# Attention scheduling in a decoder layer: the projections' saves, the z transposes and the statistics of x in other steps

## The chip, the cores and the metric

One core of a Trainium2 chip runs the whole program. The metric is the device time of one execution in microseconds; less is better.

## The reference

A decoder layer on x of shape (8, 512, 512): self-attention, a retention-like cross-attention on a context, and a gated feed-forward part, each followed by a residual sum and a layer norm. The change touches the self-attention alone:

```python
kv = _ln(x, kvn_w, kvn_b) @ kv_w + kv_b          # 16 heads of 32
q = (_ln(x, qn_w, qn_b) @ q_w + q_b).reshape(b, c, HEAD, HD).transpose(0, 2, 1, 3)
q = _rotary(q, x, rh_w, rh_b)                     # radius per row from x @ rh_w
k = _rotary(k, x, rh_w, rh_b)
qn = _ln(q, ln_w, ln_b)
kn = _ln(k, ln_w, ln_b)
scores = jnp.einsum('bhqd,bhkd->bhqk', qn, kn) / np.sqrt(HD)
attn = jax.nn.softmax(scores, axis=-1)
a = jnp.einsum('bhqk,bhkd->bhqd', attn, v)
return a.transpose(0, 2, 1, 3).reshape(b, c, dims) @ out_w + out_b
```

Everything is float32.

## The kernel before

The three parts run one after the other, each as a block with one instruction stream per engine; semaphores alone order the engines against each other. In the attention part the work is cut into units: unit U = 4b + g is batch b and head group g (4 heads of 32). There are 32 units. A loop covers most batches, and `unit(b, g, left, more)` is written once for every engine. Inside a unit each engine walks 16 steps, `for i in range(T * HG)`, and tables of step numbers at the top of the file (lines 31 to 43) say at which i each piece of work stands in its queue. Each queue is executed strictly in the order written. So a table entry fixes not only when a piece may run but also what runs ahead of it.

The pipeline is three units deep. While unit U computes its key scores, exponentials and weighted sums, the engines also do, for later units:

- U + 1: `query_scores` m = 0 to 15 on TensorE (two banks in turn, so score m waits for `row_max` m - 2), `row_max` m on VectorE, then `transpose_max` on TensorE and `save_max` on ScalarE (the row maxima as extra rows of `stack`).
- U + 2: the per-head layer norm. VectorE `head_mean` (reads what POOL's `rotate` wrote), POOL `centre`, ScalarE `square`, VectorE `head_var`, POOL `head_norm`, TensorE `turn_heads`, ScalarE `turn_high`, VectorE `turn_low`, and SyncE's 24 transfers of `regroup` into `stack`.
- U + 3: the projection. TensorE's `project_item` m = 0 to 15 (row tile t = m // 4, slice k = m % 4, three matmuls of 384 columns each, lines 697 to 699), VectorE's `save_qkv` t (lines 428 and 430: PSUM plus bias into `a_qk` and `a_v`), then POOL's `rotate`.

`project_item` takes the bank `bank_t[t % one]` with one = 1 at g = 0 and one = 2 else; the first item of a tile waits for the save that frees its bank:

```python
                    if t < one:
                        pe.wait_ge(nTlo_done, 2 * (U + 1) + t + 1)
                    else:
                        pe.wait_ge(qkv_saved, T * (U + 3) + t + 1 - one)
```

`normalise` (lines 472 and 474) divides the weighted sums of a finished unit in four column slices: slices 0 and 1 at the end of the unit (i = 15), 2 and 3 at i = 0 and 1 of the next; `attn_low` follows.

At g = 0 two more pieces come in. `project_out` (lines 753 to 755) is the output projection of the batch before, four times 12 matmuls of 512 columns, each followed by `add_out` on VectorE. And z, the normalised x of the next batch, is transposed: `x_norm` on ScalarE, `transpose_z` t (line 690) on TensorE into the key-score banks, `z_high` t (line 599) on ScalarE, `z_low` t (line 420) on VectorE. `transpose_z` t with t >= 2 waits for `z_low` t - 2, and the first projection of the next unit waits for all four. At g = 2 and g = 3 VectorE gathers the statistics of the x after that: `x_stats` t (lines 380 and 381) for four row tiles, then `x_final`, POOL's `x_rstd`, and `x_shift`.

Of the kernel before, what the change touches and what calls it, by code (L numbers as in the profile page):

```python
# [23 lines left out]
G = 4  # L24
# [5 lines left out]

KS_DONE = tuple(min(4 * (i + 1) // 3, T * HG) for i in range(16))
QS_DONE = tuple(min(max(4 * (i - 1) // 3, 0), T * HG) for i in range(16))
PROJECT_DONE = (4, 8, 9, 10, 12, 14, 15, 16, 16, 16, 16, 16, 16, 16, 16, 16)
WEIGH_AT = (5, 7, 10, 13)
TURN_AT, SAVE_AFTER = ((8, 11), (8, 10)), ((0, 1, 4, 7), (0, 1, 4, 7))
OUT_AT, ADD_AFTER = (4, 5, 7, 9), (4, 6, 8, 10)
Z_AT, Z_HIGH_AT, Z_LOW_AFTER = (12, 12, 13, 13), (13, 13, 14, 14), (13, 13, 14, 14)
MAX_AT, SAVE_MAX_AT = 14, 14
X_NORM_AT, STATS_AFTER, FINAL_AFTER, SHIFT_AFTER = (6, 7, 8, 9), (5, 7), 9, 4
MEAN_AFTER, VAR_AFTER, SQUARE_AT = (0, 1), (3, 4), (1, 2)  # L40
TURN_HIGH_AT, TURN_LOW_AFTER = ((9, 12), (9, 11)), ((10, 13), (10, 12))
NORM_AFTER, ATTN_HIGH_AT, ATTN_LOW_AFTER = (15, 15, 0, 1), 2, 3
# [49 lines left out]
def attention_phase(nc, x, x1, w):  # L92
# [6 lines left out]
    with ctx:  # L99
# [264 lines left out]
        def _(dve):  # L364
# [58 lines left out]
            def save_qkv(U, g, t, bank):  # L423
                dve.wait_ge(qkv_done, T * U + t + 1)
                if t == 0:
                    if counts(U):
                        dve.wait_ge(turned, 2 * U)
                nc.vector.tensor_tensor(qk[:, t].rearrange("p h i -> p (h i)"), bank[:, 0:2 * GQ],
                                        qkv_bias[:, g, 0:2 * GQ], ALU.add)
                nc.vector.tensor_tensor(v[:, g, t, :], bank[:, 2 * GQ:3 * GQ],  # L430
                                        qkv_bias[:, g, 2 * GQ:3 * GQ], ALU.add).then_inc(qkv_saved, 1)
# [60 lines left out]
            def unit(b, g, left, more):  # L492
                U = G * b + g
                for i in range(T * HG):
                    if left >= 1:
                        for m in within(QS_DONE, i):
                            row_max(U + 1, m)
                    if left >= 3 and i in SAVE_AFTER[g > 0]:
                        t = SAVE_AFTER[g > 0].index(i)
                        save_qkv(U + 3, (g + 3) % G, t, bank_t[0 if g == 0 else t % 2])  # L500
                    for c in range(T):
                        if i == NORM_AFTER[c] and i < 8 and counts(U):
                            normalise(U - 1, c)
                    if i == ATTN_LOW_AFTER and counts(U):
                        attn_low(U - 1, (g - 1) % G)
                    for s in range(2):
                        if left >= 2 and i == MEAN_AFTER[s]:
                            head_mean(U + 2, s)
                        if left >= 2 and i == VAR_AFTER[s]:
                            head_var(U + 2, s, g == 2)  # L510
                    for s in range(2):
                        if left >= 2 and i == TURN_LOW_AFTER[g > 0][s]:
                            turn_low(U + 2, s, bank_t[s])
                    if g >= 2 and more and i in STATS_AFTER:
                        x_stats(b + 2, 2 * (g - 2) + STATS_AFTER.index(i))
                    if g == 3 and more and i == FINAL_AFTER:
                        x_final(b + 2)
                    if g == 0 and left == 4 and counts(b) and i == SHIFT_AFTER:
                        x_shift(b + 1)
                    for t in range(T):  # L520
                        if g == 0 and counts(b) and i == ADD_AFTER[t]:
                            add_out(b - 1, t, bank_t[1])
                        if g == 0 and left == 4 and i == Z_LOW_AFTER[t]:
                            z_low(b + 1, t)
                    for c in range(T):
                        if i == NORM_AFTER[c] and i >= 8:
                            normalise(U, c)
# [60 lines left out]
        def _(act):  # L588
# [46 lines left out]
            def unit(b, g, left, more):  # L635
                U = G * b + g
                for i in range(T * HG):
                    for m in within(KS_DONE, i):
                        exps(U, m)
                    if i == ATTN_HIGH_AT and counts(U):  # L640
                        attn_hi(U - 1, (g - 1) % G)
                    for s in range(2):
                        if left >= 2 and i == SQUARE_AT[s]:
                            square(U + 2, s)
                        if left >= 2 and i == TURN_HIGH_AT[g > 0][s]:
                            turn_high(U + 2, s, bank_t[s])
                    for t in range(T):
                        if g == 0 and left == 4 and i == X_NORM_AT[t]:
                            x_norm(b + 1, t)
                        if g == 0 and left == 4 and i == Z_HIGH_AT[t]:  # L650
                            z_high(b + 1, t)
                    if i == SAVE_MAX_AT and left >= 1:
                        save_max(U + 1, (g + 1) % 2)

            act.wait_ge(load, 16 * len(loads))
            for t in range(T):
# [1262 lines left out]
```

## Time and profile before

| | |
|---|---|
| time, median of 3 runs | 2309.47 us (2306.86 to 2310.85) |
| time of the profiled execution | 2309.47 us |
| its span | 2307.4 us |
| TensorE matmul busy | 1935.2 us (84%) |
| TensorE weight load busy | 1378.8 us (60%) |
| VectorE busy | 1549.8 us (67%) |
| ScalarE busy | 913.7 us (40%) |
| POOL busy | 954.9 us (41%) |

The attention part takes the first 1202 us of the span. Matmuls overlap each other in the profile (a matmul of 384 columns is shown as 0.34 us long and the next starts 0.18 us after it), so durations don't add up; starts are the better measure. An idle time in brackets counts from the end shown for the instruction before.

Engines by name: PE is TensorE's matmuls, PEld its weight loads, DVE is VectorE, ACT is ScalarE, POOL is GpSimd.

### The profile page before, as it was taken

The numbers are of one execution on the slowest core, as the hardware profiler recorded it, in microseconds if no ns is written. First come the engines' busy times: TensorE is split into PE (matmuls) and PEld (weight loads), VectorE is DVE, ScalarE is ACT, GpSimd is POOL, SyncE is SP. The second block draws the span as 40 slices with busy tenths as digits, with TensorE's granted clock in tenths as the row PEclk, the third lists the DMA queues.
The fourth block names the chain that finished last, engine by engine and source line by source line (L and its number), as shares of the span: only waits on it lengthen the run. The fifth ranks groups of instructions, "written<-read, shape, count | busy, mean of one in ns | idle before, by whom it ended". The sixth has DMA issues, their size and how long they took to land. (4 is left out here: it accounts for less than half of the span.)

```text
span 2307.4 us, 30224 instructions
## 1 busy us (share of the span) xinstructions
PE 1935.2 (84%) x9560; PEld 1378.8 (60%) x9560; DVE 1549.8 (67%) x2942; ACT 913.7 (40%) x1532; POOL 954.9 (41%) x849
## 2 busy tenths in 40 slices
PE   4589999999999999999866999999858877788862
PEld 4455655556565565656335888888746656666641
DVE  4558678686767868676627666666445676776765
ACT  2044444444444444443422222222125565555653
POOL 1667767575775767577302222222102111222121
PEclk9689999999999999999787999999979998998985
DMA  4122132222213222222313111111030122012111
GB/s 134 28 65 78 48 94 55 84 52 69 80 42 109 50 86 55 58 69 48 92 41 146 55 55 55 55 55 55 37 114 19 55 74 74 33 40 73 55 37 55
DMA packets 90746, 148.67 MB, mean 64 GB/s; under 512 B 16560, under 2 KB 19632, under 8 KB 90672
## 3 DMA queue, kind: packets, MB, share of 16 engines
q1 hardware_dynamic: 90672, 147.76, 21.5%
q8 instruction: 37, 0.61, 0.1%
q14 instruction: 37, 0.30, 0.0%
HBM read 63.82 MB, written 33.55 MB: 42 GB/s over the span
## 5 line engine op out<-in xcount | busy, mean ns | idle before, releaser
L464 DVE TENSOR_REDUCE a_neg_max<-a_max 128x1 f32<-128x512 f32 x512 | 338.2, 687 | 216.5 <-PE a_max L720 212.6
L626 ACT ACTIVATE a_probs<-a_exp 128x512 f32<-128x512 f32 x512 | 290.3, 594 | 480.0 <-PE a_exp L735 474.8
L720 PE MATMUL a_max<-a_stack 96*128 96x512 f32 x512 | 236.0, 479 | 38.7 <-DVE a_neg_max L464 32.0
L1477 POOL TENSOR_TENSOR f_mixed<-f_tw,f_beta 128x512 f32<-128x512 f32 x64 | 96.1, 1521 | 348.7 <-DVE f_beta L1576 175.6
L311 POOL TENSOR_TENSOR a_rstd<-a_rstd,a_minus_half 128x16 f32<-128x16 f32 x64 | 191.8, 2996 | 71.2 <-DVE a_rstd L449 71.2
L735 PE MATMUL a_exp<-a_stack 100*128 100x512 f32 x512 | 197.6, 428 | 25.2 <-ACT a_probs L626 19.3
L697 PE MATMUL a_t<-a_w_hi,a_zT_hi 128*128 128x384 f32 x512 | 188.7, 369 | 32.4 <-DVE a_v L430 24.4
L720 PEld LDWEIGHTS a_max<-a_stack 96*128 96x128 f32 x512 | 100.1, 197 | 163.3 <-DVE a_neg_max L464 100.2
L699 PE MATMUL a_t<-a_w_hi,a_zT_lo 128*128 128x384 f32 x512 | 184.8, 361 | 0.0
L698 PE MATMUL a_t<-a_w_lo,a_zT_hi 128*128 128x384 f32 x512 | 184.3, 360 | 0.0
L1027 POOL TENSOR_TENSOR r_part<-r_part 128x512 f32<-128x512 f32 x32 | 45.8, 1432 | 315.3 <-DVE r_part L1074 315.3
L1747 PE MATMUL f_l<-f_h_hi,f_w_hi 128*128 128x512 f32 x240 | 110.6, 461 | 74.1 <-DVE f_h_lo L1490 73.5
L305 POOL TENSOR_TENSOR a_n<-a_n,a_mean 128x512 f32<-128x512 f32 x64 | 67.1, 1048 | 178.6 <-DVE a_mean L438 178.4
L746 PE MATMUL a_o<-a_probs,a_v 128*32 128x512 f32 x1024 | 139.0, 615 | 0.9 <-ACT a_probs L626 0.9
L472 DVE RECIPROCAL a_inverse<-a_sum 128x128 f32<-128x128 f32 x128 | 122.0, 953 | 21.5 <-PE a_sum L746 18.0
L746 PE MATMUL a_sum<-a_probs,a_ones 128*32 128x512 f32 x1024 | 135.9, 603 | 0.0
L735 PEld LDWEIGHTS a_exp<-a_stack 100*128 100x128 f32 x512 | 103.1, 203 | 53.7 <-ACT a_probs L626 31.4
L697 PEld LDWEIGHTS a_t<-a_w_hi,a_zT_hi 128*128 128x128 f32 x512 | 104.7, 205 | 44.5 <-DVE a_v L430 31.6
L1490 DVE TENSOR_TENSOR f_h_lo<-f_full,f_h_hi 128x512 fp32r<-128x512 f32 x104 | 70.4, 690 | 79.2 <-ACT f_h_hi L1655 78.4
L1149 ACT ACTIVATE r_kq_hi<-r_part 128x512 fp32r<-128x512 f32 x64 | 36.8, 623 | 218.8 <-POOL r_part L1028 218.8
L1747 PEld LDWEIGHTS f_l<-f_h_hi,f_w_hi 128*128 128x128 f32 x240 | 50.5, 210 | 107.2 <-DVE f_h_lo L1490 63.9
L1747 PE MATMUL f_w<-f_xT_hi,f_w_hi 128*128 128x512 f32 x256 | 104.6, 409 | 9.7 <-DVE f_xT_lo L1490 9.7
(239 smaller groups left out, 4906.0 us busy)
## 6 DMA issues: line engine op xcount, KB each, us to landing
a_stack<-a_nT_hi SPq DMA_DIRECT2D x512, 64.0 KB, 2.0
a_stack<-a_nT_lo SPq DMA_DIRECT2D x256, 64.0 KB, 2.0
a_z<-x SPq DMA_DIRECT2D x8, 1024.0 KB, 7.1
a_y<-x SPq DMA_DIRECT2D x8, 1024.0 KB, 5.3
x<-a_y SPq DMA_DIRECT2D x8, 1024.0 KB, 4.2
r_xn<-x SPq DMA_DIRECT2D x8, 1024.0 KB, 5.7
r_cn<-ctx SPq DMA_DIRECT2D x8, 1024.0 KB, 7.8
x<-r_xn SPq DMA_DIRECT2D x8, 1024.0 KB, 4.3
```

What stands on the lines that cost most here:

```text
L311: nc.gpsimd.tensor_tensor(rstd[:, c], rstd[:, c], minus_half[:, :], ALU.pow).then_inc(pool_step, 1)
L464: nc.vector.tensor_reduce(neg_max[:, t, ROW + h:ROW + h + 1], bank_max[i % 2][:, :], AX_X, ALU.max, negate=True).then_inc(max_done, 1)
L472: nc.vector.reciprocal(inverse[:, at], bank_sum[:, at]).then_inc(dve_step, 1)
L626: nc.scalar.activation(probs[:, kt % 2, h, :], bank_exp[i % 2][:, :], ACT.Exp, scale=float(1.0 / np.sqrt(np.float32(HD)))).then_inc(exp_do ...
L697: mm(bank, zT_hi[:, k, at], w_hi[:, k, g, :], start=k == 0, stop=False)
L698: mm(bank, zT_hi[:, k, at], w_lo[:, k, g, :], start=False, stop=False)
L699: last = mm(bank, zT_lo[:, k, at], w_hi[:, k, g, :], start=False, stop=k == K - 1)
L720: mm(bank_max[i % 2][:, :], stack[0:ROW, par, h, t * P:(t + 1) * P], stack[0:ROW, par, HG + h, :], start=True, stop=True).then_inc(score_d ...
L735: mm(bank_exp[i % 2][:, :], stack[0:ROW + HG, par, HG + h, kt * P:(kt + 1) * P], stack[0:ROW + HG, par, h, :], start=True, stop=True).then ...
L746: last = mm(bank[at, :], ones[:, :] if sums else v[:, g, kt, at], probs[:, kt % 2, h, :], start=kt == 0, stop=kt == T - 1, tile_position=( ...
L1477: nc.gpsimd.tensor_tensor(mixed[:, j % 2, :], tw[:, par, j, :], beta[:, :], ALU.mult).then_inc(product_done, 1)
L1747: mm(bank, a_hi, b_hi, start=first, stop=False)
```

## The change

The change only moves instructions in the queues of TensorE, VectorE and ScalarE; it adds and removes none.

- PROJECT_DONE: project items 6 and 7 go from i = 1 to i = 2, item 8 from i = 2 to i = 3.
- SAVE_AFTER: `save_qkv` t goes from i = 0, 1, 4, 7 to i = 1, 2, 4, 7 at g = 0 and to i = 2, 3, 5, 8 at g = 1 to 3. Within one i it now stands behind `normalise`, `attn_low`, `head_mean` and `head_var` instead of ahead of them.
- Z tables: `transpose_z` from i = 12, 12, 13, 13 to 12, 13, 14, 15; `z_high` and `z_low` from 13, 13, 14, 14 to 13, 14, 15, 15. On ScalarE `save_max` (i = 14) now stands ahead of `z_high`.
- Statistics: `x_stats` from two at g = 2 and two at g = 3 (i = 5, 7) to all four at g = 2 (i = 6, 9, 11, 13); `x_final` at g = 3 from i = 9 to i = 6; `x_shift` from g = 0, i = 4 of the next batch to g = 3, i = 13.

```diff
-PROJECT_DONE = (4, 8, 9, 10, 12, 14, 15, 16, 16, 16, 16, 16, 16, 16, 16, 16)
+PROJECT_DONE = (4, 6, 8, 10, 12, 14, 15, 16, 16, 16, 16, 16, 16, 16, 16, 16)
-TURN_AT, SAVE_AFTER = ((8, 11), (8, 10)), ((0, 1, 4, 7), (0, 1, 4, 7))
+TURN_AT, SAVE_AFTER = ((8, 11), (8, 10)), ((1, 2, 4, 7), (2, 3, 5, 8))
-Z_AT, Z_HIGH_AT, Z_LOW_AFTER = (12, 12, 13, 13), (13, 13, 14, 14), (13, 13, 14, 14)
+Z_AT, Z_HIGH_AT, Z_LOW_AFTER = (12, 13, 14, 15), (13, 14, 15, 15), (13, 14, 15, 15)
-X_NORM_AT, STATS_AFTER, FINAL_AFTER, SHIFT_AFTER = (6, 7, 8, 9), (5, 7), 9, 4
+X_NORM_AT, STATS_AFTER, FINAL_AFTER, SHIFT_AFTER = (6, 7, 8, 9), (6, 9, 11, 13), 6, 13
...
# VectorE's unit()
-                    if left >= 3 and i in SAVE_AFTER[g > 0]:
-                        t = SAVE_AFTER[g > 0].index(i)
-                        save_qkv(U + 3, (g + 3) % G, t, bank_t[0 if g == 0 else t % 2])
                     for c in range(T):
                         if i == NORM_AFTER[c] and i < 8 and counts(U):
                             normalise(U - 1, c)
...
                             head_var(U + 2, s, g == 2)
+                    if left >= 3 and i in SAVE_AFTER[g > 0]:
+                        t = SAVE_AFTER[g > 0].index(i)
+                        save_qkv(U + 3, (g + 3) % G, t, bank_t[0 if g == 0 else t % 2])
...
-                    if g >= 2 and more and i in STATS_AFTER:
-                        x_stats(b + 2, 2 * (g - 2) + STATS_AFTER.index(i))
+                    if g == 2 and more and i in STATS_AFTER:
+                        x_stats(b + 2, STATS_AFTER.index(i))
                     if g == 3 and more and i == FINAL_AFTER:
                         x_final(b + 2)
-                    if g == 0 and left == 4 and counts(b) and i == SHIFT_AFTER:
-                        x_shift(b + 1)
+                    if g == 3 and more and i == SHIFT_AFTER:
+                        x_shift(b + 2)
...
# ScalarE's unit()
+                    if i == SAVE_MAX_AT and left >= 1:
+                        save_max(U + 1, (g + 1) % 2)
                     for t in range(T):
                         if g == 0 and left == 4 and i == X_NORM_AT[t]:
                             x_norm(b + 1, t)
                         if g == 0 and left == 4 and i == Z_HIGH_AT[t]:
                             z_high(b + 1, t)
-                    if i == SAVE_MAX_AT and left >= 1:
-                        save_max(U + 1, (g + 1) % 2)
```

## Rows read from the trace of the kernel before

**Rows 1.** Windows, units g=0 to g=3: stretch, length, busy by engine, PEclk, DMA.

```profile
522.50:565.10 42.60, 40.18 (x221) 27.19 (x219) 25.91 (x51) 18.30 (x30) 26.45 (x26) 1.00 0.23 63
565.10:597.60 32.50, 28.97 (x157) 18.21 (x158) 23.84 (x46) 13.69 (x23) 21.15 (x20) 0.95 0.39 111
597.60:628.40 30.80, 29.02 (x158) 17.81 (x158) 25.68 (x51) 13.49 (x22) 21.45 (x20) 0.94 0.22 51
628.40:659.00 30.60, 28.89 (x157) 17.87 (x157) 26.62 (x60) 13.50 (x22) 23.21 (x21) 0.94 0.22 51
```

**Rows 2.** Waits of PE at g = 0: total us, times, longest.

```profile
PE a_t L697 <- DVE a_v L430: 1.3, 2, 1.1
...
PE a_max L720 <- DVE a_neg_max L464: 0.4, 1, 0.4
```

**Rows 3.** Timeline of DVE, head of g=0: start, us, instruction, [idle, releaser].

```profile
521.95 0.96 DVE L472 RECIPROCAL a_inverse<-a_sum 128x128 f32<-128x128 f32 x1 [0.15 <-PE a_sum L746]
...
523.28 0.96 DVE L472 RECIPROCAL a_inverse<-a_sum 128x128 f32<-128x128 f32 x1
...
525.42 0.42 DVE L428 TENSOR_TENSOR a_qk<-a_t,a_qkv_bias 128x256 f32<-128x256 f32 x1 [0.85 <-POOL a_n L297]
525.77 0.28 DVE L430 TENSOR_TENSOR a_v<-a_t,a_qkv_bias 128x128 f32<-128x128 f32 x1
...
527.40 0.69 DVE L436 TENSOR_REDUCE a_mean<-a_n 128x16 f32<-128x512 f32 x1 [0.16 <-DVE a_o L474]
528.12 0.17 DVE L438 TENSOR_SCALAR a_mean<-a_mean 128x16 f32<-128x16 f32 x1
```

**Rows 4.** Timeline of PE, head of g = 0.

```profile
524.54 0.49 PE L735 MATMUL a_exp<-a_stack 100*128 100x512 f32 x1
526.10 0.45 PE L697 MATMUL a_t<-a_w_hi,a_zT_hi 128*128 128x384 f32 x1 [1.07 <-DVE a_v L430]
...
534.10 0.40 PE L753 MATMUL a_t<-a_wo_hi,a_attnT_hi 128*128 128x512 f32 x1
```

**Rows 5.** Timeline of PE, ACT, DVE, tail of g = 0.

```profile
561.81 1.04 PE L746 MATMUL a_sum<-a_probs,a_ones 128*32 128x512 f32 x8
...
564.10 1.19 ACT L599 ACTIVATE a_zT_hi<-a_exp 128x512 fp32r<-128x512 f32 x2 [2.86 <-PE a_exp L690]
...
564.50 0.60 PE L726 MATMUL a_max<-a_ident,a_neg_max 128*100 128x128 f32 x4
564.73 1.29 DVE L420 TENSOR_TENSOR a_zT_lo<-a_exp,a_zT_hi 128x512 fp32r<-128x512 f32 x2 [0.85 <-ACT a_zT_hi L599]
565.32 1.87 ACT L617 ACTIVATE a_stack<-a_max 4x2048 fp32r<-4x2048 f32 x1
...
566.19 0.44 PE L697 MATMUL a_t<-a_w_hi,a_zT_hi 128*128 128x384 f32 x1 [1.09 <-DVE a_zT_lo L420]
```

**Rows 6.** Timeline of DVE, first saves of g=1 and g=3.

```profile
569.21 0.42 DVE L428 TENSOR_TENSOR a_qk<-a_t,a_qkv_bias 128x256 f32<-128x256 f32 x1 [0.67 <-PE a_t L699]
...
630.68 0.42 DVE L428 TENSOR_TENSOR a_qk<-a_t,a_qkv_bias 128x256 f32<-128x256 f32 x1 [0.24 <-PE a_t L699]
```

**Rows 7.** Timeline of DVE, late g=2 and start of g=3.

```profile
617.02 0.68 DVE L380 BATCH_NORM_STATS2 a_stats<-a_z 128x6 f32<-128x512 f32 x1
617.62 1.02 DVE L381 SCALAR_TENSOR_TENSOR a_inverse<-a_z,a_rh_w 128x512 f32<-128x512 f32 x1
...
623.95 1.40 DVE L464 TENSOR_REDUCE a_neg_max<-a_max 128x1 f32<-128x512 f32 x2 [1.62 <-PE a_max L720]
...
627.82 0.96 DVE L472 RECIPROCAL a_inverse<-a_sum 128x128 f32<-128x128 f32 x1
```

**Rows 8.** Timeline of PE, query_scores 15 at g = 2.

```profile
625.40 0.50 PE L720 MATMUL a_max<-a_stack 96*128 96x512 f32 x1 [0.20 <-DVE a_neg_max L464]
```

**Rows 9.** Timeline of PE, item 4 at g=0 of batch 0.

```profile
126.58 0.69 PE L697 MATMUL a_t<-a_w_hi,a_zT_hi 128*128 128x384 f32 x1 [3.45 <-DVE a_v L430]
```

**Rows 10.** Windows, columns as in group 1, right after that item's start.

```profile
126.60:130.00 3.40, 3.40 (x11) 3.40 (x12) 0.69 (x2) 0.00 (x0) 1.05 (x1) 0.50 0.41 96
```

## Prediction

> **What bounds the kernel now.** Only the attention phase is touched, so I read its steady part first. The windows view by unit comes first [rows 1]: a batch is four units, g = 0, 1, 2, 3, of 42.6, 32.5, 30.8 and 30.6 us, 136.5 us together, and TensorE is busy in 40.2, 29.0, 29.0 and 28.9 us of them. TensorE is therefore the nearest bound, with 9.4 us of idle per batch to win back. VectorE looks relaxed at 25.9, 23.8, 25.7 and 26.6 us, but its work is not spread evenly. The granted clock is 1.00 at g = 0 and 0.95 or 0.94 in the other three, so each of those loses about (1 - 0.945) x 30.7 = 1.7 us to a short stretch at 1.2 GHz.
>
> Then the waits, and the timelines of VectorE and TensorE at the head of a unit. When the last `weigh` of a unit ends, VectorE starts its normalisations at once, at 521.95 in the batch shown [rows 3], and stays busy, nearly without a gap, through four `normalise`, two `head_mean`, two `save_qkv`, `row_max` 0 to 2, `attn_low` and `head_var` 0. Only then can `query_scores` 4 go. From there TensorE is busy almost to the end of the unit. So a unit is a VectorE chain of about 11.5 us (the head) and then a TensorE chain. What matters in the head is which results TensorE waits for, and where in VectorE's queue they stand, since nothing in that queue overtakes.
>
> **Head of g = 0: `save_qkv` goes behind more work.** At g = 0 all four projections share one bank, so project item 4 (in i = 1) waits for `save_qkv` 0. Before, that save stands behind two normalisations and starts at 525.42, after 0.85 us of waiting for POOL; TensorE's item 4 starts at 526.10, after 1.07 us idle [rows 3, 4]. After, it stands in i = 1 behind normalisations 2 and 3 and both means. From the rows: a `normalise` every 1.33 us (521.95 to 523.28), a mean 0.89 us (527.40 to 528.29) and some 0.9 with the step to the next, a save 0.63 us (525.42 to 526.05) [rows 3]. Four, two and one of them: 5.3 + 1.8 + 0.6 = 7.7 us after 521.95, that is 529.65, and item 4 at 529.7: 3.6 us later. POOL's turning ends at 525.4 and is no longer waited for, as the second mean starts near 528.
>
> Part of this comes back. From item 4 to the first `project_out` TensorE now takes 8.0 us (526.10 to 534.10) [rows 4], with a wait of 1.3 - 1.1 = 0.2 us for a save and one of 0.4 us for `row_max` in it [rows 2]. Each such break also shows the end of a matmul that else overlaps the next, and counting starts instead of waits I get 6.5 us of work. A new break of some 0.4 us comes, because item 8 now needs `save_qkv` 1, which follows `row_max` 0 and items 6 and 7. So about 6.9 us instead of 8.0: the head costs 3.6 - 1.1 = 2.5 us (if the break is nothing 2.1, if nothing else comes back 3.6). After that TensorE has work up to the end of the unit, with nothing to hide the delay. Seven units (batches 1 to 7) x 2.5 = 17.5. In batch 0 there is nothing to normalise and the save waits for POOL anyway, so only one mean is added: 0.9. Sum **+18.4**.
>
> The idle stretch in front of item 4 grows from 1.1 to some 4.7 us. The trace has one such: in batch 0, item 4 comes after 3.45 us idle [rows 9], and the next 3.4 us are granted 0.50 with TensorE busy throughout [rows 10]. After the 1.1 us breaks of the steady batches the clock stays at 1.00 [rows 1]. Lost is half of 3.4 us, 1.7, if the fall lies wholly on work, and nothing if it lies on the idle stretch. I take half, 0.85 x 7 = **+6.0** (bounds 0 and 12).
>
> **Tail of g = 0: z and `save_max`.** Before, the four transposes of z are done by 564.5, z_high 2 and 3 (1.19 us for the two) end at 565.3, z_low 2 and 3 at 566.02, and the next unit's first projection starts at 566.19; `save_max` on ScalarE comes last, 565.32 to 567.19, where nothing waits for it [rows 5]. After, z 1 comes behind `weigh`, z 2 behind `transpose_max`, z 3 in i = 15, and `save_max` stands on ScalarE ahead of z_high 1. With one z transpose gone from in front, `weigh` ends near 562.6, z 1 and `transpose_max` (0.60 each) at 563.6. Then, one after the other: `save_max` 1.87 (565.5), z_high 1 0.6 (566.1), z_low 1 0.7 (566.8), z 3 0.6 (567.45), z_high 3 0.65 (568.1), z_low 3 0.7 (568.85), and the first projection at 569.0. That is 2.8 us later. VectorE's first normalisation in this i = 15 is behind z_low 3 too, so the head of g = 1 starts 2.8 us later as a whole. 7 batches x 2.8 = **+19.6** (bounds 1.9 and 3.5 each: without the 0.9 of handshakes, with one more). The idle stretches of TensorE here may lower the clock as well, but the start of g = 1 has TensorE waiting for VectorE in any case, so I take nothing for that; uncovered it would be 1.7 x 7 = 12.
>
> **Head of g = 1, 2, 3.** The same VectorE work in another order: the saves come one step later, and PROJECT_DONE moves items 6 to 8 one step with them. Before, save 0 comes so early that it waits for items 0 to 3: 0.67 us at g = 1, 0.24 at g = 3, and as much at g = 2 [rows 6]. After, there is always something to do: -(0.67 + 0.24 + 0.24) = -1.15 per batch, x 7 = **-8.1**. The other way round, item 8 now waits for save 0, at 4 x 1.33 + 1.8 + 0.65 (`row_max` 0) + 0.6 = 8.4 us from the start of the head, and items 8 to 11 with their scores need 3.1 us more: `query_scores` 4 at 11.5, against 11.4 by VectorE's own queue. A tie, so no more to be won. The means come 0.9 us earlier, and POOL and ScalarE with them, but `head_var` doesn't.
>
> **Statistics of x.** One `x_stats` is 1.6 us (617.02 to 618.64) [rows 7]. Two stood in g = 2 and two in g = 3, in i = 5 and 7, where VectorE idles behind TensorE. Now all four are in g = 2, in i = 6, 9, 11, 13. The first two fall into such idle time. The third stands between `row_max` 12 (starts 623.95) and 13, and `query_scores` 15 needs 13: 623.95 + 0.65 + 1.6 + 0.65 = 626.85 instead of 625.40 [rows 7, 8], 1.5 us late. Then `turn_low`, `row_max` 14 and 15 until 628.7, the fourth until 630.2, and only then the normalisations of g = 3, which now start at 627.82 [rows 7]: 2.4 us. In g = 3 VectorE is relieved by 3.3 us, but in idle time. Six batches x 2.4 = **+14.4** (bounds 0, if the fourth hides and the third finds slack, and 3.2, two whole ones). `x_final` in i = 6 and `x_shift` (0.16 us) in i = 13 lie beside waits: nothing; uncovered, 0.16 x 7 = 1.
>
> **Sum.** 18.4 + 6.0 + 19.6 - 8.1 + 14.4 = 50.3. The profiled execution took 2309.47 us, its span 2307.4, and it is the median of the runs: 2309.5 + 50.3 = **2359.8 us**.
>
> **The rivals.**
> 1. The clock stays up. The 18 short falls at g = 1, 2, 3 (six batches) come with the present lengths; with TensorE's waits gathered elsewhere they may not come: 18 x 1.7 = 31 us back, 2329. Against it: the wait in each head grows to about 2 us in one piece.
> 2. More falls of the clock. Each idle stretch of 4 us or so, at the head and at the tail of g = 0, is followed by 3.4 us at 1.2 GHz, and all of it lies on work: 1.7 instead of 0.85 at 7 heads, and 1.7 at 7 tails, 6 + 12 = 18 us more, 2377.8. For it: the one such stretch in the trace was followed by a fall [rows 9, 10]. Against it: at g = 1 VectorE's queue covers a slow TensorE. The Trainium skill speaks for this rival ("TensorE: Matmul & The Clock Gate", Part 1, on what is actually happening): slow is the default state, and only activity lifts it. By that rule no long idle stretch goes unpaid, and the sum is the 2377.8; the trace agrees in the one case that it has.
> 3. The statistics are hidden: without that term 2345.4.
> 4. The other side. TensorE, not VectorE's queue, sets the head of g = 1 to 3, and the earlier means free ScalarE and so the key scores. Then the idle of those units, 32.5 + 30.8 + 30.6 - 86.9 = 7.0 us [rows 1] less the 1.1 us behind z [rows 5], and the clock's 5.1 us could come back: 11.0 us per batch, against costs of 2.5 + 0.85 + 2.8 + 2.4 = 8.55. It decides once more than 8.55 of the 11 return; all of it gives -2.45 x 7 = -17, 2292. Against it: VectorE has no idle of over 0.3 us in the head of g = 2 and 3, and the saves stand before `query_scores` 4 in both orders.
> 5. The change moves nothing that matters: the delays at g = 0 find slack that I don't see, 2309.5.
>
> **Chances.** Forecast 0.50, rival 1 0.15, rival 2 0.15, rival 3 0.11, rival 4 0.05, rival 5 0.04. A measurement of this kernel tells apart about 0.2%, 4.6 us: faster 0.05, same 0.04, slower 0.91. The range takes in rivals 1 to 3 and the bounds of the terms: 2325 to 2385.
>
> **What would show it.** In the profile after: item 4 at g = 0 (L697) waiting for `a_v` by 4 to 5 us instead of 1.1; `a_zT_hi` on ScalarE behind the activation that writes `a_stack`, and L697 waiting for `a_zT_lo` by more than 1 us at the start of g = 1; unit g = 0 at 45 to 47 us from `transpose_max` to the next, g = 1 at 34 or more; `query_scores` 15 at g = 2 waiting 1.5 us. A granted clock below 1.00 at g = 0. I am wrong if z 3 doesn't wait for z_low 1 behind `save_max`, if the three later units shrink by over 2 us each, or if the clock there is 1.00.

## The result and the profile after

The changed kernel takes 2387.85 us (median of 4 runs, 2382.08 to 2388.36) beside 2310.16 us (2306.86 to 2311.92) for the kernel before: ratio 1.0333, 95% interval 1.0312 to 1.0352, 77.7 us slower. The direction was forecast; the size was 50.3 us, and the time lies 2.9 us above the range. The profiled execution has a span of 2385.8 us (before 2307.4). The attention part ends at 1276.9 us instead of 1201.5, so 75.4 of the 78.4 us are there.

One batch in the windows view, units g = 0 to 3 (columns as in [rows 1]):

```profile
552.50:597.90 45.40, 40.35 (x215) 28.26 (x214) 25.48 (x48) 16.63 (x27) 24.39 (x23) 0.92 0.21 57
597.90:634.00 36.10, 30.27 (x165) 19.69 (x164) 24.76 (x47) 15.29 (x25) 20.50 (x20) 0.91 0.36 102
634.00:666.20 32.20, 28.32 (x158) 18.11 (x157) 27.31 (x55) 13.51 (x22) 23.05 (x22) 0.95 0.22 51
666.20:699.10 32.90, 28.27 (x158) 18.06 (x157) 26.56 (x57) 13.50 (x22) 24.40 (x23) 0.95 0.20 46
```

Against [rows 1] the units are 2.8, 3.6, 1.4 and 2.3 us longer, and the granted clock, 1.00 at g = 0 before, is now 0.92 there and 0.91 at g = 1.

**Head of g = 0.** PE's waits in that unit, DVE's timeline at `save_qkv` 0, PE's from item 4 on, and the windows before and after the start of item 4:

```profile
PE a_t L697 <- DVE a_v L430: 5.0, 1, 5.0
```
```profile
559.13 0.17 DVE L438 TENSOR_SCALAR a_mean<-a_mean 128x16 f32<-128x16 f32 x1
559.34 0.42 DVE L428 TENSOR_TENSOR a_qk<-a_t,a_qkv_bias 128x256 f32<-128x256 f32 x1
559.68 0.28 DVE L430 TENSOR_TENSOR a_v<-a_t,a_qkv_bias 128x128 f32<-128x128 f32 x1
```
```profile
560.02 0.69 PE L697 MATMUL a_t<-a_w_hi,a_zT_hi 128*128 128x384 f32 x1 [4.99 <-DVE a_v L430]
560.51 0.52 PE L698 MATMUL a_t<-a_w_lo,a_zT_hi 128*128 128x384 f32 x1
...
568.33 0.40 PE L753 MATMUL a_t<-a_wo_hi,a_attnT_hi 128*128 128x512 f32 x1
```
```profile
556.80:560.20 3.40, 0.18 (x1) 0.18 (x2) 3.02 (x8) 0.00 (x0) 1.87 (x2) 0.50 0.46 107
560.20:563.60 3.40, 3.40 (x10) 3.21 (x11) 0.40 (x1) 0.83 (x2) 0.23 (x1) 0.50 0.45 105
563.60:567.00 3.40, 3.37 (x17) 2.81 (x17) 2.26 (x6) 2.56 (x6) 0.00 (x0) 1.00 0.41 96
```

Item 4 starts 7.5 us after the start of the unit, where 7.2 was forecast and 3.6 stood before [rows 4]. The clock is at 1.2 GHz from 556.8 to 563.6: one half lies on the wait, the other on 3.4 us in which TensorE is busy throughout and its matmuls start 0.32 us apart instead of 0.18. `save_qkv` 0 (559.34) now follows four normalisations and two means, with one gap of 0.18 us among them. So it is in batches 1, 3 and 4. In batches 2, 5 and 6 the fall starts only at item 4 and is 3.4 us long, all of it on work; the unit takes 45.3 us then and 45.4 or 45.5 in the others.

**Tail of g = 0.** Timeline of PE, ACT and DVE, answering to [rows 5]:

```profile
597.73 0.60 PE L690 MATMUL a_exp<-a_ident,a_z 128*128 128x128 f32 x4
597.93 1.87 ACT L617 ACTIVATE a_stack<-a_max 4x2048 fp32r<-4x2048 f32 x1 [2.97 <-PE a_max L726]
599.82 1.08 ACT L599 ACTIVATE a_zT_hi<-a_exp 128x512 fp32r<-128x512 f32 x2
600.45 1.29 DVE L420 TENSOR_TENSOR a_zT_lo<-a_exp,a_zT_hi 128x512 fp32r<-128x512 f32 x2 [3.45 <-ACT a_zT_hi L599]
601.27 1.11 PE L690 MATMUL a_exp<-a_ident,a_z 128*128 128x128 f32 x4 [2.94 <-DVE a_zT_lo L420]
602.42 0.60 ACT L599 ACTIVATE a_zT_hi<-a_exp 128x512 fp32r<-128x512 f32 x1 [1.51 <-PE a_exp L690]
603.05 0.69 DVE L420 TENSOR_TENSOR a_zT_lo<-a_exp,a_zT_hi 128x512 fp32r<-128x512 f32 x1 [1.31 <-ACT a_zT_hi L599]
603.66 0.95 DVE L472 RECIPROCAL a_inverse<-a_sum 128x128 f32<-128x128 f32 x1
603.90 0.69 PE L697 MATMUL a_t<-a_w_hi,a_zT_hi 128*128 128x384 f32 x1 [1.52 <-DVE a_zT_lo L420]
```

This is the forecast chain link by link: `save_max`, z_high 1, z_low 1 (with z_high 2 and z_low 2 right behind them, shown together as x2), z 3, z_high 3, z_low 3, first projection. The last starts 6.0 us after the unit ends instead of 1.1 (603.90 - 597.90; 566.19 - 565.10 before). One link is not as forecast: z 3 takes 1.11 us instead of 0.60, at the low clock:

```profile
601.10:604.50 3.40, 1.71 (x6) 1.32 (x7) 2.09 (x4) 0.60 (x1) 0.00 (x0) 0.51 0.42 97
```

**Statistics.** DVE at the end of g = 2, and PE's `query_scores` 15 there, answering to [rows 7, 8]:

```profile
663.28 0.51 PE L720 MATMUL a_max<-a_stack 96*128 96x512 f32 x1 [1.74 <-DVE a_neg_max L464]
664.94 0.68 DVE L380 BATCH_NORM_STATS2 a_stats<-a_z 128x6 f32<-128x512 f32 x1
665.54 1.15 DVE L381 SCALAR_TENSOR_TENSOR a_inverse<-a_z,a_rh_w 128x512 f32<-128x512 f32 x1
...
666.89 0.96 DVE L472 RECIPROCAL a_inverse<-a_sum 128x128 f32<-128x128 f32 x1 [0.20 <-DVE a_inverse L381]
```

`query_scores` 15 waits 1.74 us (forecast 1.5; this wait includes the 0.20 of before), and the fourth `x_stats` stands ahead of the first normalisation of g = 3, as forecast. Not forecast is what `x_final` in its new place does beside POOL:

```profile
685.24 1.33 POOL L318 TENSOR_TENSOR a_n<-a_n,a_head_w 128x512 f32<-128x512 f32 x1
685.46 1.15 DVE L403 TENSOR_SCALAR a_per_step<-a_per_step 128x4 f32<-128x4 f32 x1
...
686.65 1.29 POOL L320 TENSOR_TENSOR a_n<-a_n,a_head_b 128x512 f32<-128x512 f32 x1
...
687.05 0.93 DVE L409 TENSOR_SCALAR a_eps_next<-a_per_step 128x4 f32<-128x4 f32 x1
```

Two instructions on 4 elements per partition take 1.15 and 0.93 us, and each ends within 0.05 us of the end of POOL's multiplication or sum running beside it. This is batch 3, and batch 2 is alike: 1.74 us more in all. In the other four batches it is one instruction, L401, that takes 1.30 to 1.33 us instead of 0.23, 1.1 us more:

```profile
L401 DVE TENSOR_SCALAR a_per_step<-a_per_step,a_rh_b x8: 223/764/1334, 20.2 to 978.9; 128x4 f32<-128x4 f32 x8
```

(durations min/median/max in ns; two of the eight are those of the first two x, ahead of the units).

### The profile page after: what moved, and what is told of

Same layout as the page of the kernel before. It is cut to its first block and busy times, and to the rows that moved or that the text cites. A ratio compares the mean times of both kernels' runs of the same rounds, so it can differ in the third digit from the quotient of the medians.

```text
span 2385.8 us, 30230 instructions
## 1 busy us (share of the span) xinstructions
PE 1949.7 (82%) x9560; PEld 1408.7 (59%) x9560; DVE 1564.9 (66%) x2942; ACT 913.2 (38%) x1532; POOL 955.1 (40%) x849
## 5 line engine op out<-in xcount | busy, mean ns | idle before, releaser
L697 PE MATMUL a_t<-a_w_hi,a_zT_hi 128*128 128x384 f32 x512 | 200.1, 391 | 98.9 <-DVE a_v L430 87.7
L720 PE MATMUL a_max<-a_stack 96*128 96x512 f32 x512 | 228.4, 472 | 40.0 <-DVE a_neg_max L464 35.8
L311 POOL TENSOR_TENSOR a_rstd<-a_rstd,a_minus_half 128x16 f32<-128x16 f32 x64 | 186.3, 2912 | 131.1 <-DVE a_rstd L449 131.1
L698 PE MATMUL a_t<-a_w_lo,a_zT_hi 128*128 128x384 f32 x512 | 190.7, 373 | 0.0
L699 PE MATMUL a_t<-a_w_hi,a_zT_lo 128*128 128x384 f32 x512 | 190.2, 371 | 0.0
L697 PEld LDWEIGHTS a_t<-a_w_hi,a_zT_hi 128*128 128x128 f32 x512 | 111.3, 217 | 122.8 <-DVE a_v L430 103.8
L698 PEld LDWEIGHTS a_t<-a_w_lo,a_zT_hi 128*128 128x128 f32 x512 | 111.4, 218 | 8.7
```

The costliest lines, as they stand in the source:

```text
L311: nc.gpsimd.tensor_tensor(rstd[:, c], rstd[:, c], minus_half[:, :], ALU.pow).then_inc(pool_step, 1)
L697: mm(bank, zT_hi[:, k, at], w_hi[:, k, g, :], start=k == 0, stop=False)
L698: mm(bank, zT_hi[:, k, at], w_lo[:, k, g, :], start=False, stop=False)
L699: last = mm(bank, zT_lo[:, k, at], w_hi[:, k, g, :], start=False, stop=k == K - 1)
L720: mm(bank_max[i % 2][:, :], stack[0:ROW, par, h, t * P:(t + 1) * P], stack[0:ROW, par, HG + h, :], start=True, stop=True).then_inc(score_d ...
```

## The experiments

The next table is worked out from the traces and used throughout: the length of each unit of one steady batch (batch 3) from one `transpose_max` to the next, in us, and in brackets how much of it was granted 1.2 GHz. Batches of one kernel differ in their falls: g = 3 of p, for one, takes 30.9 to 31.1 us with a fall in the four other batches of 1 to 5.

```
                      g=0         g=1         g=2         g=3
before                42.6 (0)    32.5 (3.4)  30.8 (3.4)  30.7 (3.4)
after                 45.4 (6.8)  36.1 (6.8)  32.2 (3.4)  32.9 (3.4)
a_saves               47.1 (6.8)  31.2 (0)    31.1 (3.4)  31.1 (3.4)
b_z                   41.2 (0)    37.3 (6.8)  30.5 (3.4)  30.6 (3.4)
d_g0_saves_back       41.5 (0)    36.1 (6.8)  32.5 (3.4)  32.1 (3.4)
e_after_fill          43.8 (0)    36.5 (6.8)  33.9 (6.8)  30.3 (0)
f_after_final9        46.3 (6.8)  36.1 (6.8)  33.7 (6.8)  30.8 (3.4)
p_after_stats_back    45.9 (6.8)  36.1 (6.8)  31.1 (3.4)  29.6 (0)
g_after_savemax_last  46.1 (6.8)  34.3 (3.4)  32.2 (3.4)  33.3 (3.4)
q_saves_fill          45.8 (0)    32.6 (3.4)  31.1 (3.4)  31.1 (3.4)
c_stats               42.2 (0)    32.4 (3.4)  33.5 (6.8)  33.4 (6.8)
l_final_sooner        42.0 (0)    32.2 (3.4)  30.5 (3.4)  32.0 (3.4)
i_var_later           41.9 (0)    30.8 (0)    32.4 (6.8)  31.4 (3.4)
j_saves_g1_only       42.6 (0)    31.2 (0)    29.7 (0)    29.5 (0)
k_stats_only          42.6 (0)    32.5 (3.4)  33.7 (6.4)  29.8 (0.4)
n_stats_final6        42.0 (0)    31.4 (0)    33.0 (3.4)  33.6 (6.8)
m_g1_and_final        42.0 (0)    32.6 (3.4)  29.7 (0)    32.1 (3.4)
```

**Each part alone, on the kernel before.** a_saves takes the saves part (both tables and the place behind `normalise` and the means), b_z the z tables with `save_max`, c_stats the statistics:

```diff
# a_saves
-PROJECT_DONE = (4, 8, 9, 10, ...)
+PROJECT_DONE = (4, 6, 8, 10, ...)
-SAVE_AFTER = ((0, 1, 4, 7), (0, 1, 4, 7))   # ahead of normalise
+SAVE_AFTER = ((1, 2, 4, 7), (2, 3, 5, 8))   # behind head_mean, head_var
# b_z
-Z_AT, Z_HIGH_AT, Z_LOW_AFTER = (12, 12, 13, 13), (13, 13, 14, 14), (13, 13, 14, 14)
+Z_AT, Z_HIGH_AT, Z_LOW_AFTER = (12, 13, 14, 15), (13, 14, 15, 15), (13, 14, 15, 15)
# c_stats
-STATS_AFTER, FINAL_AFTER, SHIFT_AFTER = (5, 7), 9, 4
+STATS_AFTER, FINAL_AFTER, SHIFT_AFTER = (6, 9, 11, 13), 6, 13
```

> The kernel before with the saves alone moved (SAVE_AFTER, their place behind the means, PROJECT_DONE). The prediction as put on record: 18.4 + 6.0 - 8.1 = 16 us slower, 2326. The theory read from the two traces, that the granted clock falls right where TensorE's queue of project items 4 to 11 has become the bound: the head of g = 0 costs 4.2 us in seven batches (3.9 later at item 4 plus half of 3.4 us at 1.2 GHz, less what comes back), the heads of g = 1 to 3 gain 0.1 to 0.4 where the fall has only moved, and units 26 and 27, which had no fall, lose 1.0 to 1.3 each: 27 to 33 us slower, about 2340. If it comes out at 16, the clock is not the reason for the miss.

> The kernel before with the z tables and save_max ahead of z_high alone. As predicted: 2.8 x 7 = 20 us slower, 2329.5. The theory from the traces: 3.5 us per batch, as transpose_z 3 and the first projections run at 1.2 GHz after the idle stretch, less about 1.4 where the fall later in g = 1 goes away: between 18 and 25 us, so close to the prediction; what tells is the trace: transpose_z 3 at about 1.1 us for four instead of 0.6, and L697 waiting for a_zT_lo in two pieces of 3 and 1.5 us.

> The kernel before with the statistics alone moved (x_stats all at g = 2, x_final in i = 6, x_shift in i = 13 of g = 3). As predicted: 2.4 x 6 = 14 us slower, 2324. The theory from the traces: the same 2.4 us, and on top 1.0 us for x_final, whose small instructions (L403, L409) take 1.15 and 0.92 us instead of 0.17 beside POOL's work, and 0.3 to 0.5 us for x_shift: 6 x 3.8 = 23 us slower, 2333. Rival to that: the long small instructions fall into VectorE's idle time also here, and it stays at 14.

Measured: a_saves 2355.43 us, ratio 1.0214 (1.0197 to 1.0231), +48; b_z 2337.79, 1.0130 (1.0113 to 1.0146), +30; c_stats 2342.03, 1.0158 (1.0141 to 1.0175), +34.5 (2307.53 before). The runs of a_saves spread from 2345.56 to 2359.57 us, and its trace is of the fastest. All three cost, so rival 3 falls. Their sum, 112 us, is far over the 77.7 of all together, by more than that spread: the parts do not add. One reason besides the falls of the clock stands in VectorE's queue at the head of g = 0. In a_saves the small instruction of the first `head_mean` takes 1.03 us instead of 0.17, as POOL's L325 (535.75 to 538.23) runs beside it:

```profile
537.23 1.03 DVE L438 TENSOR_SCALAR a_mean<-a_mean 128x16 f32<-128x16 f32 x1
```

It is so in batches 1 to 6 of a_saves, f, p and q (0.85 to 1.14 us), and item 4 starts 8.0 to 8.1 us into the unit there. In the changed kernel POOL is through with L325 before that mean, L438 takes 0.17 us and item 4 starts at 7.5. So the statistics' part, which costs elsewhere, gives back some 0.6 us per batch at this place.

**Parts taken back from the changed kernel.** d_g0_saves_back puts the saves of g = 0 where they were, p_after_stats_back all of the statistics, g_after_savemax_last only `save_max`:

```diff
# d_g0_saves_back (and at g = 0 ahead of normalise again)
-SAVE_AFTER = ((1, 2, 4, 7), (2, 3, 5, 8))
+SAVE_AFTER = ((0, 1, 4, 7), (2, 3, 5, 8))
# p_after_stats_back
-STATS_AFTER, FINAL_AFTER, SHIFT_AFTER = (6, 9, 11, 13), 6, 13
+STATS_AFTER, FINAL_AFTER, SHIFT_AFTER = (5, 7), 9, 4
# g_after_savemax_last, ScalarE: save_max(U + 1, ...) again behind z_high(b + 1, t)
```

> The kernel after with the saves of g = 0 back where they were (save 0 in i = 0, all ahead of the normalisations). If the head of g = 0 costs 4.2 us per batch as the traces show, and a clock that no longer falls there gives nothing more: 7 x 4.2 + 0.7 = 30 us back, 2358. By the prediction's own terms 18.4 + 6.0 = 24 us back, 2364. POOL's turning is no longer late there, so save 0 may come 0.85 us earlier than in the kernel before: then up to 6 us more back, 2352.

> The kernel after with the whole statistics' part undone, that is the saves' and the z part together. If the parts add up: 2387.9 - 34.5 = 2353. If only the forecast term and the 1 us of x_final seen in its trace are there: 2387.9 - 6 x 3.7 = 2366. The saves and z parts alone cost 48 and 30 us: added, 2386, so a sum above all three would say that the clock's falls are shared between parts.

> The kernel after, with save_max behind z_high again on ScalarE in i = 14 (z_high 2 and 3 stay in i = 15). The tail's chain is then z_high 1, z_low 1, z 3, z_high 3, z_low 3, with save_max beside z 3: 1.87 us shorter by the prediction's sum where save_max ends before z_high 3 is due. z_high 1 can go at 597.5 then instead of 599.8, but save_max (1.87 us) now stands ahead of z_high 2 and 3, so z_high 3 goes at about 600 instead of 602.4: 2.3 us less per batch, plus up to 1 us as z 3 and the first projections run at full clock: 7 x 2.3 to 3.3 = 16 to 23 us faster, 2365 to 2372. If the order on ScalarE is not what holds the tail, no change: 2388.

Measured: d 2355.40, ratio to before 1.0213 (1.0196 to 1.0230), 32.5 us less than the changed kernel; p 2369.72, 1.0255 (1.0238 to 1.0272), 18 less; g 2377.60, 1.0303 (1.0285 to 1.0321), 10 less, where 16 to 23 had been expected: its units g = 1 are 1.0 to 2.2 us shorter than in the changed kernel, not 2.3 to 3.3. In d unit g = 0 is back at the full clock and 3.9 us shorter:

```profile
541.30:582.80 41.50, 39.38 (x215) 26.74 (x214) 25.19 (x48) 16.70 (x27) 24.40 (x23) 1.00 0.23 63
```

So the head of g = 0 is the largest single item. The statistics cost 18 us in place, where the term said 14.4; alone, c_stats, they cost 34.5.

**The clock at the head of g = 0.** e_after_fill gives TensorE work during its long wait: 22 matmuls of 384 columns into the second bank, which is free then, and whose result is overwritten. q_saves_fill does the same on a_saves.

```diff
+FILL = 22
...
+                    if i == 0 and g == 0 and left >= 3:
+                        pe.wait_ge(nTlo_done, 2 * (U + 1) + 2)
+                        for _ in range(FILL):
+                            mm(bank_t[1][:, 0:3 * GQ], zT_hi[:, 0, 0:P], w_hi[:, 0, 0, :], start=True, stop=True)
```

> The kernel after, with 22 more matmuls of 384 columns (4 us at full clock) at g = 0 between the key score of i = 0 and project item 4, into the bank that nothing uses at that time; their result is overwritten. TensorE waits there for save 0 for 5.0 us anyway, so their work costs nothing, and they keep TensorE busy. If the clock's fall there is what the head loses beyond the late save, the granted clock stays at 1.00 from item 4 on and each of seven batches gains 1.4 to 1.7 us: 10 to 12 us faster than the kernel after, 2377. If the fall costs only the 0.85 us of the prediction: 6 us, 2382. If the fall has another cause than the idle stretch, it stays and the time is that of the kernel after, 2388.

> The kernel before with the saves' part alone and 22 matmuls of 384 columns into an unused bank in TensorE's wait ahead of project item 4 at g = 0, as in the earlier run on the kernel after (16 us there). Without them it was 2355. If the clock's fall behind that wait makes the head of g = 0 as dear as it is: the clock stays at 1.00 in all units g = 0, and 7 x 1.6 to 2.5 = 11 to 18 us come back, 2340. If not: 2355.

Measured: e 2372.02, 1.0278 (1.0259 to 1.0297), 16 less than the changed kernel; q 2343.05, 1.0146 (1.0124 to 1.0169), 12 less than a_saves. The timeline of PE in e, and the windows around item 4 (the added lines move the numbers by one, so L698 is the first matmul of item 4):

```profile
550.17 4.05 PE L817 MATMUL a_t<-a_w_hi,a_zT_hi 128*128 128x384 f32 x22
555.34 0.45 PE L698 MATMUL a_t<-a_w_hi,a_zT_hi 128*128 128x384 f32 x1 [1.11 <-DVE a_v L431]
```
```profile
552.30:555.70 3.40, 2.29 (x13) 1.97 (x13) 2.83 (x8) 0.00 (x0) 2.06 (x2) 1.00 0.46 106
555.70:559.10 3.40, 3.39 (x18) 2.82 (x17) 1.49 (x4) 1.77 (x4) 0.04 (x1) 1.00 0.41 96
```

Item 4 still starts 7.5 us into the unit (555.34 - 547.8), and the unit takes 43.8 us instead of 45.4. Nothing else differs at this head, so the fall costs 1.6 us and the queue 43.8 - 41.5 = 2.3. Over batches 1 to 6 and the last g = 0 the seven units are 11.6 us shorter than in the changed kernel; batch 0 gives 2.4 more. In q the same units shrink by 1.3 to 2.4 us, but at g = 1 a fall is there in every batch where a_saves has it in two, so less is left of the gain.

**The statistics in steps.** k_stats_only moves `x_stats` alone on the kernel before, n_stats_final6 also `x_final`, o_stats_shift13 also `x_shift`; f_after_final9 puts `x_final` of the changed kernel back to i = 9.

```diff
-STATS_AFTER, FINAL_AFTER, SHIFT_AFTER = (5, 7), 9, 4          # before
+STATS_AFTER, FINAL_AFTER, SHIFT_AFTER = (6, 9, 11, 13), 9, 4  # k
+STATS_AFTER, FINAL_AFTER, SHIFT_AFTER = (6, 9, 11, 13), 6, 4  # n
+STATS_AFTER, FINAL_AFTER, SHIFT_AFTER = (6, 9, 11, 13), 9, 13 # o and, on the changed kernel, f
```

> The kernel before with the four x_stats alone moved to g = 2 (i = 6, 9, 11, 13); x_final stays in i = 9 of g = 3 and x_shift in i = 4 of g = 0. It splits the 34.5 us that the statistics' part cost by itself. The prediction's term, 2.4 us in each of six batches: 14 us slower than before, 2322. The revised theory: the same 2.4 us and one more fall of the clock per batch behind query_scores 15's wait, 1.5 us where transpose_max and the first projections run at 1.2 GHz: 6 x 3.9 = 23 us, 2331; the rest of the 34.5 is then x_final and x_shift beside POOL.

> The kernel before with x_stats at g = 2 (i = 6, 9, 11, 13) and x_final in i = 6 of g = 3; x_shift stays. Without x_final's move it was 2322.5. If x_final in i = 6 is what costs (its instructions wait for the end of POOL's beside them, and row_max 6 stands behind it): 15 to 20 us more, 2340. If x_shift costs: no more than 2325.

> The kernel before with x_stats at g = 2 and x_shift in i = 13 of g = 3; x_final stays in i = 9. x_shift takes 0.65 us there instead of 0.16, beside POOL, just ahead of the normalisations, so the head of g = 0 starts up to 0.35 us later: 6 x 0.35 = 2 us more than 2322.5, 2325. If x_shift is behind the 21 us: 2335 or more.

> The kernel after, with x_final back from i = 6 to i = 9 of g = 3 and nothing else. In the trace after it takes 3.35 us instead of 1.6, as L403 and L409 take about 1 us each while POOL works in head_norm, and query_scores 8 waits 0.97 us behind it. If that is the place of the 1 us per batch that the prediction put at nothing: 6 x 1.0 = 6 us faster than after, 2382. If the long instructions only follow from POOL being at work wherever x_final stands, it costs as much in i = 9: 2388.

Measured: k 2322.51, 1.0050 (1.0033 to 1.0067), +13.3, close to the term of 14.4; n 2336.75, 1.0118 (1.0097 to 1.0140), 14 more; o 2324.15, 1.0059 (1.0040 to 1.0078), 1.6 more than k, which is within the spread of either. So `x_final`, costed at nothing, costs as much as all `x_stats` when moved on top of them. The steps do not add either: c_stats, which is all three, cost 34.5. One thing that comes with the move is in the rows of L403 (durations min/median/max in ns; n first, then k):

```profile
L403 DVE TENSOR_SCALAR a_per_step<-a_per_step x8: 170/1194/1199, 20.6 to 943.4; 128x4 f32<-128x4 f32 x8
```
```profile
L403 DVE TENSOR_SCALAR a_per_step<-a_per_step x8: 170/170/170, 20.8 to 938.0; 128x4 f32<-128x4 f32 x8
```

In all six batches of n L403 takes 1.19 or 1.20 us and L409 0.91, 1.8 us more than in k. But the place alone costs too. In l_final_sooner (below), where `x_final` stands one step sooner than before and all its instructions are as short as before, `query_scores` waits longer at g = 3 (total, times, longest; l first, then before), and the unit takes 32.0 us for 30.7 with the same 3.4 us at the low clock:

```profile
PE a_max L720 <- DVE a_neg_max L464: 2.4, 3, 1.8
```
```profile
PE a_max L720 <- DVE a_neg_max L464: 0.9, 3, 0.5
```

And in n unit g = 3 has two or three falls of the clock where k has one or none; with all this it is 1.9 to 4.7 us longer, and g = 0 gets 0.6 back. How the 14 us divide between the three is not shown. In f, L403 is short again (DVE, 170 ns) and g = 3 is 2.1 us shorter,

```profile
691.36 0.17 DVE L403 TENSOR_SCALAR a_per_step<-a_per_step 128x4 f32<-128x4 f32 x1
```

yet f takes 2389.57 us, 1.0363 (1.0346 to 1.0380): nothing gained. Its g = 2 has one more fall and is 1.5 longer, and g = 0 is 0.9 longer: `x_rstd` on POOL comes later, with it L325, and L438 takes 0.86 us beside it, so that item 4 starts at 8.1 us into the unit for 7.5. The experiment confirms the contention of `x_final` and shows no price for it, as it brings in another one.

**Nearer the kernel before.** Three small edits tested whether an earlier or later piece helps: i_var_later (`head_var` at i = 4 and 5), l_final_sooner (`x_final` at i = 8), and j_saves_g1_only, which takes the saves part at g = 1 alone. m_g1_and_final is j with `x_final` at i = 8.

```diff
# i
-VAR_AFTER = (3, 4)
+VAR_AFTER = (4, 5)
# l, m
-FINAL_AFTER = 9
+FINAL_AFTER = 8
# j, m: at g == 1 only, behind head_var
+PROJECT_DONE_1 = (4, 6, 8, 10, 12, 14, 15, 16, 16, 16, 16, 16, 16, 16, 16, 16)
+SAVE_AFTER_1 = (2, 3, 5, 8)
```

> The kernel before with one table changed: head_var in i = 4 and 5 instead of 3 and 4. If VectorE's queue ahead of row_max 2 sets the head of every unit (the prediction's reading), query_scores 4 comes 0.85 us earlier in each of the 30 units that have a head_var there, and the time falls by up to 25 us, to 2283, less what POOL's later head_norm gives back (its chain ends 3.3 us before turn_heads needs it) and what the clock does; I expect 2290. If TensorE's own queue sets the head, or the clock gives it back, it stays at 2308.

> The kernel before with x_final in i = 8 instead of 9 of g = 3. POOL waits 1.40 us for it there before it can turn the next heads, and VectorE waits 0.85 us for POOL at the head of g = 0. If no contention comes in, item 4 at g = 0 starts up to 0.85 us sooner in six batches: 3 to 5 us faster, 2303. If x_final's small instructions now wait for the end of POOL's instructions beside them, as in the trace of the changed kernel (1.15 and 0.92 us instead of 0.17), query_scores 9 and 10 get later by 1 us or more and it is 0 to 6 us slower.

> The kernel before with the new place of the saves and project items at g = 1 alone. There, with the saves' part alone, the unit took 31.2 us instead of 32.5 and the clock did not fall in it. If that carries over: 7 x 1.3 = 9 us faster, 2298.5. If only the place of the fall depends on the whole sequence of units, it turns up elsewhere and the time is within 3 us of before.

> Both of the two edits above, the saves of g = 1 in their new place and x_final in i = 8: if each gains by itself, 12 to 14 us faster than before, 2295. If one of them gives nothing it shows here as the other one's time.

Measured: i 2313.55, 1.0026 (1.0015 to 1.0038), slower where a gain was expected (its attention part ends at 1201.7 us for 1201.5, so nothing is won or lost there, and its falls stand elsewhere); l 2312.11, 1.0008 (0.9998 to 1.0017), the same; **j 2299.13 (2298.80 to 2299.94), 0.9957 (0.9940 to 0.9973), 10 us faster than before**; m 2313.35, 1.0019 (1.0009 to 1.0028), the gain gone. The batch of j, in the windows view, and its longest wait at g = 1 (item 8 is L702 in its numbering):

```profile
518.20:560.80 42.60, 40.16 (x221) 27.14 (x219) 25.91 (x51) 18.31 (x30) 26.47 (x26) 1.00 0.23 63
560.80:592.00 31.20, 26.90 (x157) 16.96 (x158) 23.71 (x46) 13.69 (x23) 20.50 (x20) 1.00 0.40 116
592.00:621.70 29.70, 27.54 (x158) 16.60 (x157) 25.39 (x51) 13.50 (x22) 21.11 (x19) 1.00 0.23 53
621.70:651.20 29.50, 27.56 (x158) 16.66 (x157) 26.51 (x60) 13.49 (x22) 24.26 (x23) 1.00 0.23 54
```
```profile
PE a_t L702 <- DVE a_v L432: 2.7, 1, 2.7
```

The granted clock is 1.00 in all four units. At g = 2 and 3 the queues of j are those of the kernel before, instruction for instruction, and the units are 1.1 and 1.2 us shorter: that is the price of one fall of 3.4 us there. Unit g = 1, whose queues did change, has no fall either and is 1.3 shorter. The attention part of j ends at 1186.8 us for 1201.5; of these 14.7 us, 4.1 are lost again behind it, in code that is the same. Item 8 waits 2.7 us at g = 1 and no fall follows; in the changed kernel item 8 waits 1.8 us at g = 2, and a fall does follow:

```profile
PE a_t L697 <- DVE a_v L430: 1.8, 1, 1.8
```
```profile
641.90:645.30 3.40, 3.40 (x11) 3.12 (x11) 3.17 (x9) 0.90 (x2) 1.38 (x1) 0.53 0.42 97
```

## Why the prediction was wrong

The forecast was 50.3 us; the attention part grew by 75.4. By batch, forecast first: batch 0 5.0 and 9.2; each of batches 1 to 5 7.4 and 10.4 (10.1 to 10.7); batch 6 5.0 and 10.3; the last g = 0 3.35 and 5.1; the units after it 0 and -1.0. The remaining 3.0 us of the span lie behind the attention part, whose code was not touched; that stretch is 1105.0 to 1110.0 us in the traces of these kernels, and what moves it stays open. They are as much as the time lies above the range, so that it fell outside and not just inside is chance; the 25.1 us missing in the attention part are not. And differences of a few us between whole times, as of i, l and m to before, say little of the attention part.

1. **Head of g = 0, the queue: right.** 2.5 per batch forecast, 2.3 measured (e less d); item 4 at 7.5 us for 7.2.
2. **Head of g = 0, the clock: mis-sized.** The term was +6.0, 0.85 per head, half of a fall of 3.4 us taken to lie on idle time. Measured, 3.4 to 3.9 us of work ran at the low clock in the steady batches' heads and 4.9 in the last; where the fall is 6.8 us long, the rest of it lies on the wait. It costs 1.6 per head, 11.6 over the seven (e against after), close to the bound of 12. The one such stretch that the prediction had pointed there: TensorE was busy throughout its 3.4 us [rows 9, 10].
3. **Tail of g = 0: right in its links, 1.0 short.** The first projection starts 4.9 later in the unit, the unit before it is 1.1 shorter: 3.8 for 2.8. Half of the difference is z 3 at 1.2 GHz, 1.11 for 0.60, where the prediction took "nothing" for the clock; most of the other half is that g = 0 gives back 1.1 (d against before) instead of 1.5. VectorE's queue at g = 1 does cover part: g = 0 and g = 1 together, less the 3.9 of the head, grow by 2.5, forecast 2.8 - 0.67 = 2.1.
4. **Heads of g = 2 and 3: the -8.1 did not come.** With the statistics back (p, batches 1 to 5) and a fall in them they are 0.1 shorter to 0.3 longer than before at g = 2 and 0.3 to 0.5 longer at g = 3, where -0.24 each was forecast. Without a fall g = 3 takes 29.6, and in j, whose saves stand there as before, 29.5; batch 6 of p, without falls, has 29.3 and 29.1 for 29.5 and 29.2. So the saves' new order wins 0.2 at most. With a fall it mostly loses. The fall then stands earlier, from 7.6 to 9.3 us into the unit on, behind the wait for `a_v`, for 10.2 before; that this is why it is dearer is argued, not shown. In batch 6 the kernel before has no falls at all (g = 2 and 3: 29.5 and 29.2 us) and the changed one has one in each (30.5 and 30.5), with the same queues there as p: 1.2 and 1.4 per fall.
5. **Statistics: `x_stats` right, `x_final` wrong.** 13.3 for 14.4 (k). `x_final` "beside waits: nothing" fails, at 14 us on top of k: its instructions wait out POOL's (1.1 us more in four batches of the changed kernel, 1.7 in two), and `query_scores` waits for what now stands behind it. `x_shift` (1.6 for 1) is not clear of the spread. In the changed kernel the three together cost 18, less than the 29 of the steps on the kernel before; 0.6 us per batch of the difference is what they give back at L438.

The clock, net of the falls that the kernel before has too, I put together so, as an estimate from the units. Batches 1 to 5: 1.6 at the head of g = 0, and about 0.6 because the falls at g = 2 and 3 cost more in a head (at g = 1 z 3's 0.5 and some 0.5 in the head only replace the fall that stood in the middle before): 2.2 each, 11. Batch 6, where nothing is replaced: 1.6 + 1.0 + 2.3 (30.5 + 30.5 - 29.5 - 29.2) = 4.9. Unit 28: 44.9 us, with the fill 42.7, 2.2. Batch 0: some 3, since its g = 2 has two falls for one. That is about 21 us against +6.0 in the sum, which had 0.85 at seven heads and nothing at the tail or at g = 2 and 3. The clock is the step that failed: 5.6 us of it are shown by e, and with some 15 us by the estimate it is the largest part of the miss of 25. For the other 10 there are three causes of the queues, sized only roughly: `x_final` (7.8 us longer over six batches, partly in idle time, and earlier in the queue), the gain at g = 2 and 3 that didn't come (0.48 x 6 = 2.9), and the smaller return at the tail (0.4 x 7 = 2.8). This split is arithmetic over units; only the 1.6 and the 1.1 to 1.2 per fall come from pairs of kernels that differ in nothing else there.

Rival 2, more falls of the clock, comes nearest, at 2377.8 still 10 us low. Its half at the heads has the measured size (12 for 11.6); its 1.7 at each tail is more than the 0.5 of z 3 and some 0.5 in the head of g = 1. Time at 1.2 GHz over the first 28 units went from 72.9 to 144.7 us. Its objection, that VectorE covers a slow TensorE at g = 1, was partly true. The rule it leaned on, in the Trainium skill under "TensorE: Matmul & The Clock Gate", Part 1, is that slow is the default and only activity lifts the clock; the trace agrees at both long stretches (0.50 around 560.2, and z 3 at 1.11 us). Rival 4, on the other side, is not seen, though j shows that its clock half exists: without falls, and with the saves of g = 1 moved, a batch takes 133.0 us for 136.5. That is also what rival 1 hoped for, at 1.7 us per fall where 1.1 to 1.2 were measured; the changed kernel has more falls, not fewer.

Not tried: filling the waits at g = 1 to 3, where both projection banks are in use. Open: why a wait of 2.7 us in j is followed by no fall and one of 1.8 in the changed kernel is. In p item 8 waits 1.8 us both at g = 2 and at g = 3 of batch 3, and only the first is followed by a fall.

## What to carry to other kernels

Before moving an instruction behind others in a queue, price the wait that it makes twice: its length, and the granted clock of the work behind it, with how much of a fall lies on work. An order can win or lose by the clock alone, so edits of 1 us per unit don't add and need to be timed together, not each by itself. A small VectorE instruction is cheap only where nothing on POOL holds it up; look at what POOL runs beside its new place, in every batch, as the coincidence comes and goes from one to the next.

## What the runs showed of the hardware

- A fall of 3.4 us cost 1.1 to 1.2 us in the middle of a unit (j against before, g = 2 and 3), and 6.8 us half on a wait cost 1.6 (e against after). Unit g = 0 took 45.3 us with 3.4 us at the low clock (batch 2) and 45.4 with 6.8: what lies on a wait costs nothing. In p the same unit took 45.9 us with 3.3 us of its 6.8 behind the start of item 4 (batch 3), and 46.9 with 6.1 (batch 1).
- Falls come and go with edits elsewhere. j has four over its first 28 units, all in the first batch or at g = 3 of batch 5; one table entry more, m, has thirteen.
- `TENSOR_SCALAR` on 128x4 took 0.17 us alone and 1.15 or 0.93 us beside a POOL `TENSOR_TENSOR` on 128x512, ending with it; on 128x16 (L438) 0.17 and 1.03. The Trainium skill, "SBUF — State Buffer", section "Who interferes with whom", says that VectorE in a two-port mode, which `tensor_scalar` can enter, and GpSimd take a shared pair of ports in turn, each for its whole instruction. The trace fits this for these instructions, which wait however small they are, though no row tells the mode they ran in; `TENSOR_REDUCE` of `row_max` at 684.01, beside POOL's L313, kept its 0.69 us.
